# Softmax sums of an attention stage: from VectorE's transposes and reciprocal to a ScalarE copy and a GpSimd power

### What is the reference?

```python
scores = jnp.einsum('bhqd,bhkd->bhqk', Q, K) / np.sqrt(D_HEAD)
causal = jnp.tril(jnp.ones((T, T), dtype=bool))
scores = jnp.where(causal, scores, -jnp.inf)
attn = jax.nn.softmax(scores, axis=-1)
ctx = jnp.einsum('bhqk,bhkd->bhqd', attn, V)
ctx = ctx.transpose(0, 2, 1, 3).reshape(B, T, C)
attn_out = ctx @ Wo + bo
```

### What does the change do?

For the first four blocks ScalarE copies `ps_sum` to `sums` right after `ps_o`, and GpSimd raises `sums` to the power -1 into `rec_b` ahead of its product. TensorE's first weighing waits for the copy of the sums (`sums_taken`) in place of VectorE's transpose (`sum_turned`). The last half block goes through VectorE as before.

```diff
--- before.py
+++ after.py
@@ -1001,6 +1001,8 @@
         rec_t = sum_t
         rec_b = sb("rec_b", [P, OWN])
         cx = sb("cx", [P, OWN])
+        sums = sb("sums", [P, OWN])
+        minus_one = sb("minus_one", [P, 1])
         ps_m = [ctx.enter_context(nc.psum_tensor(f"ps_m{i}", [P, CHUNK], F32)) for i in range(RING)]
         ps_s = [ctx.enter_context(nc.psum_tensor(f"ps_s{i}", [P, OWN], F32)) for i in range(SCORE_BANKS)]
         ps_o = ctx.enter_context(nc.psum_tensor("ps_o", [P, OWN], F32))
@@ -1026,6 +1028,9 @@
         rec_done = sem("rec_done")
         rec_spread = sem("rec_spread")
         rec_turned = sem("rec_turned")
+        sums_taken = sem("sums_taken")
+        minus_made = sem("minus_one_made")
+        inverted = sem("inverted")
         cx_done = sem("cx_done")
         wo_loaded = sem("wo_loaded")
         wo_hi = sem("wo_hi_done")
@@ -1100,9 +1105,19 @@
 
         @block.gpsimd
         def _(pool):
+            pool.memset(minus_one[:, :], -1.0).then_inc(minus_made, 1)
+            pool.wait_ge(minus_made, 1)
+
             def divide(b):
                 g = blocks[b][0]
-                pool.wait_ge(rec_turned, b + 1)
+                if b < NB - 1:
+                    pool.wait_ge(sums_taken, b + 1)
+                    pool.tensor_tensor(rec_b[:, columns(b)], sums[:, columns(b)],
+                                       minus_one[:, :].to_broadcast([P, blocks[b][2] - blocks[b][1]]), ALU.pow)\
+                        .then_inc(inverted, 1)
+                    pool.wait_ge(inverted, b + 1)
+                else:
+                    pool.wait_ge(rec_turned, 1)
                 pool.wait_ge(o_taken, b + 1)
 
                 pool.wait_ge(ct_split, b)
@@ -1124,6 +1139,9 @@
                 act.wait_ge(pv_done, last_step[b] + 1)
                 act.wait_ge(cx_done, b)
                 nc.scalar.activation(o_sb[:, columns(b)], ps_o[:, columns(b)], ACT.Copy).then_inc(o_taken, 1)
+                if b < NB - 1:
+                    act.wait_ge(inverted, b)
+                    nc.scalar.activation(sums[:, columns(b)], ps_sum[:, columns(b)], ACT.Copy).then_inc(sums_taken, 1)
 
             for n, (b, k) in enumerate(steps):
                 off, end = offset(n), blocks[b][2]
@@ -1192,17 +1210,15 @@
                 wide = [P, w.stop - w.start, DH]
 
                 nc.vector.transpose(sum_t[:, w, :].rearrange("p c i -> p (c i)"), ps_sum[:, c]).then_inc(sum_turned, 1)
-                dve.wait_ge(sum_turned, b + 1)
+                dve.wait_ge(sum_turned, 1)
                 nc.vector.reciprocal(rec[:, w], sum_t[:, w, 0]).then_inc(rec_done, 1)
-                dve.wait_ge(rec_done, b + 1)
+                dve.wait_ge(rec_done, 1)
                 nc.vector.tensor_copy(rec_t[:, w, :], rec[:, w].unsqueeze(2).to_broadcast(wide)).then_inc(rec_spread, 1)
-                dve.wait_ge(rec_spread, b + 1)
+                dve.wait_ge(rec_spread, 1)
                 dve.wait_ge(cx_done, b)
                 nc.vector.transpose(rec_b[:, c], rec_t[:, w, :].rearrange("p c i -> p (c i)")).then_inc(rec_turned, 1)
 
             for n, (b, k) in enumerate(steps):
-                if k == LAG and b:
-                    take_sums(b - 1)
                 for u in share[n]:
                     unit(u)
                 if b == last_block[2] + 1 and LAG < k <= LAG + KD:
@@ -1269,7 +1285,7 @@
                 if k == 0 and b:
 
                     pe.wait_ge(o_taken, b)
-                    pe.wait_ge(sum_turned, b)
+                    pe.wait_ge(sums_taken, b)
                 last = n == last_step[b]
                 for h in range(HG):
                     mm = pe.matmul(ps_o[h * DH:(h + 1) * DH, off:end], v_all[:, k, g * P + h * DH:g * P + (h + 1) * DH],
```

### What does the profiler show before the change?

How to read it: one execution, slowest core, us unless ns; L and a number is a source line. 1 busy time by engine, 2 the same in 40 slices (tenths; PEclk the granted TensorE clock), 3 DMA queues, 4 the chain that set the end, 5 groups by cost and what they waited for, 6 DMA issues and landing times. The chain is left out here.

```text
span 555.0 us, 7623 instructions; the slowest of 8 cores (544.0 to 555.0 us)
## 1 busy us (share of the span) xinstructions
PE 456.5 (82%) x2913; PEld 324.5 (58%) x2913; DVE 310.6 (56%) x589; ACT 186.5 (34%) x445; POOL 161.5 (29%) x123
## 2 busy tenths in 40 slices
PE   0461694996998959748999999999997839999996
PEld 0340583885886747533456446457675628888885
DVE  3969299377294239806767764655511575643243
ACT  2131611511514202022335444745652362324210
POOL 0645674714705500000000200200211574626410
PEclk9965788887889969958999999999998858888999
DMA  8941036064038582079223825600000552322002
GB/s 203 319 177 61 0 113 209 2 149 174 1 126 158 119 241 100 16 159 187 57 48 74 186 58 117 134 1 2 1 4 15 179 150 76 86 67 78 0 1 76
DMA packets 33593, 54.46 MB, mean 98 GB/s; under 512 B 3090, under 2 KB 10386, under 8 KB 33298
## 3 DMA queue, kind: packets, MB, share of 16 engines
q1 hardware_dynamic: 33556, 53.97, 37.0%
HBM read 41.25 MB, written 12.58 MB: 97 GB/s over the span
## 5 line engine op out<-in xcount | busy, mean ns | idle before, releaser
L1135 ACT ACTIVATE probs<-ps_s 128x256 f32<-128x256 f32 (+15 forms) x288 | 83.8, 379 | 117.2 <-PE ps_s L1261 113.7
L1252 PE MATMUL ps_s<-q_stack,k_stack 98*128 98x256 f32 (+15 forms) x288 | 67.7, 328 | 5.1 <-PEq L157 3.3
L1110 POOL TENSOR_TENSOR cx<-o_sb,rec_b 128x512 f32<-128x512 f32 (+1 forms) x5 | 5.3, 1056 | 224.5 <-DVE rec_b L1201 224.5
L1252 PEld LDWEIGHTS ps_s<-q_stack,k_stack 98*128 98x128 f32 x288 | 48.7, 194 | 32.1 <-ACT probs L1135 23.3
L1164 DVE TENSOR_REDUCE mpart<-ps_m 128x1 f32<-128x512 f32 x72 | 47.8, 688 | 27.8 <-PE ps_m L104 27.8
L104 PE MATMUL ps_m<-k_stack,q_stack 96*128 96x512 f32 x120 | 53.7, 456 | 7.9 <-DMA k_stack<-k_scratch 4.1
L1440 POOL TENSOR_TENSOR w_lo<-w_stage,w_hi 128x512 fp32r<-128x512 f32 x32 | 46.8, 1491 | 39.3 <-ACT w_hi L1455 39.3
L1167 DVE CUSTOM_DVE_ANT_0 junk_b<-ps_m,mask_keys 128x512 bf16<-128x512 f32 x48 | 32.4, 690 | 39.0 <-PE ps_m L104 38.3
L1275 PE MATMUL ps_o<-probs,v_all 128*32 128x256 f32 (+15 forms) x576 | 45.1, 386 | 0.4 <-issue 0.2
L1280 PE MATMUL ps_sum<-probs,ones 128*32 128x256 f32 (+15 forms) x576 | 43.5, 375 | 0.0
L104 PEld LDWEIGHTS ps_m<-k_stack,q_stack 96*128 96x128 f32 x120 | 22.5, 191 | 33.3 <-DVE mpart L1164 13.4
(11 more groups left out here) (194 smaller groups left out, 949.7 us busy)
## 6 DMA issues: line engine op xcount, KB each, us to landing
k_stack<-k_scratch SPq DMA_DIRECT2D x48, 256.0 KB, 6.3
k_scratch<-qk_out SPq DMA_DIRECT2D x16, 512.0 KB, 6.3
w_stage<-in_w SPq DMA_DIRECT2D x32, 256.0 KB, 3.3
xtf<-in_xt SPq DMA_DIRECT2D x4, 1024.0 KB, 7.4
xn<-in_x SPq DMA_DIRECT2D x4, 1024.0 KB, 11.1
q_stack<-q_scratch SPq DMA_DIRECT2D x12, 256.0 KB, 8.3
q_scratch<-qk_out SPq DMA_DIRECT2D x4, 512.0 KB, 2.7
v_all<-in_expert_t SPq DMA_DIRECT2D x1, 1024.0 KB, 10.9
```

The costliest lines, as they stand in the source:

```text
L1135: nc.scalar.activation(probs[n % PROBS][:, h, off:end], ps_s[(HG * n + h) % SCORE_BANKS][:, off:end], ACT.Exp, scale=SCALE).then_inc(exp_d ...
L1252: mm = pe.matmul(ps[:, off:end], ks[g % 2][0:MROWS, k // CT, h, k % CT * P:(k % CT + 1) * P], qs[g % 3][0:MROWS, h, off:end], start=True, ...
```

### How fast was the old version?

| what | value |
|---|---|
| time, median of 3 runs | 554.69 us (553.38 to 556.91) |
| the profiled execution | 556.82 us, span 555.0 us (cores 544.0 to 555.0) |
| busy share of the span | PE 82%, DVE 56%, ACT 34%, POOL 29% |
| 253 to 424 us, the attention steps: work of POOL | products and splits of four blocks |

### What was expected?

GpSimd's powers were to bound attention from the second block: three full blocks 246 us, fourth power 39.6, remaining products and splits about 4. The last split moves from 426.27 to 595.5, 169 us more: 724 us, range 650 to 745.

### Faster or slower?

Run time went up by 31.9%.

The changed kernel takes 731.98 us (median of 4 runs, 729.96 to 733.52) against 554.13 us (median of 4) for the kernel before: a ratio of 1.3195, 95% interval 1.3138 to 1.3253, so 178 us slower.

What follows compares the result with a forecast made beforehand.

Steps and rivals of the forecast that it cites:

- the price of the kernel's small powers: GpSimd's existing powers: 559 ns over one column, 1017 ns over four, so 153 ns for each further column, carried to 512.
- idle time on GpSimd: In attention, GpSimd's idle time would not hide the powers; it sets the pace from the second block on.
- the last link of its path: After attention, the output projection needs every column, so all 169 us of added time lie on the path to it.
- that term: GpSimd's powers in the first four blocks: 78.7 us each over 512 columns, 39.6 us over the fourth block's 256.
- the chain from the first power to the last split: GpSimd in attention: first power near 305.9, three full blocks 246 us, fourth power 39.6, remainder about 4, ending near 595.5.
- The way to the other side: On GpSimd, 512 columns of power stay under some 16 us, no block waits: 553 us; chance of within 1% 0.07.
- the 7.7 us of VectorE's work: Four VectorE instructions removed from each of the first four blocks: 1.92 us per block, at most 7.7 us in all.

### Why was the prediction right, and by what it fell short?

The main cause of the measured outcome, 178 us more, is the duration of the power on GpSimd: 81.9 us for 512 columns, 41.1 us for 256, 287 us in all, one after another in a stretch of attention that used to take 122 us. With a product in the power's place, which leaves the sums uninverted, and all else as changed, the instruction took 1.04 us and the kernel 572.48 us where the kernel before took 570.01 on the same chip. With the power over half the columns alone, 143 us of it less, the kernel took 601.67 us there, a loss of 31.7 us.

- The prediction carried the price of the kernel's small powers, 153 ns for each further column, on to 512. A price that grows with the columns held: 159 ns for each from 128 to 512.
- It said that idle time on GpSimd would not hide this, as from the second block on ScalarE copies a block's values only after the product of the block before, and TensorE's weighing waits for ScalarE. This held: ScalarE waited 176.3 us there, TensorE 144.9 us at block ends and 36.9 us at the output projection, 177.7 us more than before. But those waits at block ends do not set the time. With three buffers for the values and for the sums, the waits at block ends vanished, TensorE ran through most of attention at a clock of 0.99, and then stood 179.2 us in one piece ahead of the output projection; in one execution the kernel took 740.95 us where the kernel before took 570.01. What holds the end is that the output projection needs the last column that GpSimd has divided, which the prediction named as the last link of its path.
- The step that fell short is the size of that term: 78.7 and 39.6 us were put down for the powers, 81.9 and 41.1 us were measured, 11 us too little over the four; the chain from the first power to the last split was put at 289.6 us and took 301.7. As the first power also began some 3 us earlier than assumed, the last split came at 604.11 us in place of 595.5, 8.6 us later, about what the measured 731.98 us lies above the forecast 724. So the forecast came as near as it did partly by luck, as the earlier start hid over a quarter of the miss. The price per column, taken over three columns of two very short instructions, was 4% low, and the range had allowed above all for a price that falls in long rows.
- The way to the other side, in which long rows would pipeline the power down to a few microseconds, did not happen. Even then there would have been little to gain from the 7.7 us of VectorE's work: with the product in the power's place, a core at full clock needed 118.4 us from the first to the last value copy, against 118.0 before. TensorE had waited only some 1 us longer for VectorE because of the removed instructions, and the second ScalarE copy in front of its weighing cost it 1.8 us. Over the whole kernel the medians with the product were 0.4% and 1.2% above those of the kernel before on two chips, with cores at a lower clock among them; whether the handover has a part in that is not shown.

The Trainium skill, GPSIMD Engine Reference, section 3.1, puts GpSimd's two-input add at about 2.6 cycles per element, and at 4497 ns over 2048 fp32 columns. This case's trace agrees: differences over 2048 columns took 4.59 us on average in the changed kernel, and the product over 512 columns 1.26 us. The power over 512 columns, 81.9 us in the same kind of instruction, is some 65 times that product, so a rate for adds and products must not be carried to it.

### What carries over to other kernels?

Before moving work to an idle engine, look for the same operation there in the trace, at two sizes, and carry the price per element on to the new size: an engine that is idle for most of a stretch of 122 us still sets the end when it is given 287 us. Where a slow engine sets the end, more buffers move the wait of the fast engine to a later place; here they did not shorten the time. And the instructions that a change removes are worth what TensorE waited for them, here about 1 us for 7.7 us of VectorE's work.

### What did the runs show of the hardware?

- GpSimd's power has a price per column with no gain from length: 559 ns for one column, 20.71 us for 128, 41.12 us for 256, 81.9 us for 512. A product with the same broadcast operand took 1.04 us over 512 columns, with two full operands 1.28 us.
- While TensorE stood, its granted clock was 0.50, the lower of its two levels (1.2 of 2.4 GHz): in the changed kernel, 1.00 from 302 to 348 us, 0.50 from 352 to 386 us with no work on TensorE, and 1.00 again from 392 us, after it had been busy since 387. Standing was not the only occasion: in the kernel with more buffers the clock of the slowest core fell near 422 us with TensorE at work, some 15 us before the long stand, and was 0.50 from 424 to 437 us, where TensorE was busy for 12.97 us.
